# Gated delta layer: moving the query-key products with the decay from ahead of the first solver step to behind the second

### Which function is being tuned?

```python
def step(S, inp):                      # gated delta rule, 256 steps, 16 heads, 128 x 128 state
    qt, kt, vt, gt, bt = inp
    S = S * jnp.exp(gt)[..., None, None]
    v_adj = (vt - jnp.einsum('bhk,bhkv->bhv', kt, S)) * bt[..., None]
    S = S + kt[..., None] * v_adj[..., None, :]
    o = jnp.einsum('bhk,bhkv->bhv', qt, S)
    return (S, o)
...
x = _layernorm(x + _L0_attn_ref(x, ...), axis=-1)          # the layer of the change
x = _layernorm(x + _L0_xattn_ref(x, ctx_512, ...), axis=-1)
x = _layernorm(x + _L0_ffn_ref(x, ...), axis=-1)
```

### Which lines change?

The stage `at` leaves the end of the list's first part, where it stood behind `ksqs` and ahead of the projections, `solve0` of the second chunk and `jac` 0. It is put behind `jac` 1 and `solve1` of the second chunk, ahead of a GpSimd mask and one convolution tap. The instructions of the stage stay as they are, two of 128x512 for each of the four groups.

```diff
     order = [("pre",), ("z", 0), ("solve0", 0), ("kv",), ("silu_q",), ("squares",), ("krs",), ("z", 1), ("solve1", 0), ("decay", 0),
              ("solve2", 0), ("decay", 1), ("knorm",), ("ssq",), ("z", 2), ("state", 0), ("kht",), ("state", 1),
-             ("z", 3), ("kk",), ("ksqs",), ("at",)]
+             ("z", 3), ("kk",), ("ksqs",)]
...
     behind = {0: [("onorm", 0)], 1: [("solve1", 1)], 3: [("solve2", 1)], 5: [("outs",)], 6: [("osum",), ("ot", 0)],
               7: [("ot_gate", 0), ("onorm", 1)], 11: [("ot", 1)], 12: [("ot_gate", 1)]}
+    for n, stage in ((1, ("at",)),):
+        behind[n] = behind.get(n, []) + [stage]
```

### What does the profiler show before the change?

The page is one execution under the profiler, slowest core; times in us unless marked ns, Lnnn a source line. Parts: engine busy times, 40 slices in busy tenths (PEclk is TensorE's granted clock), DMA queues, the critical chain, the costliest instruction groups (busy, mean ns, idle before and its releaser), DMA issues. The chain is left out here.

```text
span 443.5 us, 7986 instructions; the slowest of 8 cores (435.0 to 443.5 us)
## 1 busy us (share of the span) xinstructions
PE 382.1 (86%) x3027; PEld 309.6 (70%) x3027; DVE 244.1 (55%) x464; ACT 240.0 (54%) x500; POOL 258.7 (58%) x224
## 2 busy tenths in 40 slices
PE   3587887989999899996879978785999999889993
PEld 3586886978669786694546853764888888665782
DVE  1553786287752877536445145652776555635544
ACT  3666355935349344592313441447876865645760
POOL 1556597759947599666370074294695955522432
PEclk9798899999999999997989999996999999999998
DMA  7995042000019000640000720899889758000001
GB/s 181 318 285 186 9 137 96 1 2 1 1 54 302 16 1 1 229 129 0 2 1 1 187 86 13 183 271 266 275 215 243 228 166 194 3 0 2 0 2 47
DMA packets 11702, 48.08 MB, mean 108 GB/s; under 512 B 1296, under 2 KB 1808, under 8 KB 9872
## 3 DMA queue, kind: packets, MB, share of 16 engines
q1 hardware_dynamic: 11664, 47.57, 37.5%
HBM read 47.04 MB, written 0.52 MB: 107 GB/s over the span
## 5 line engine op out<-in xcount | busy, mean ns | idle before, releaser
L585 PE MATMUL bank<-xh,w_high 128*128 128x256 f32 x192 | 62.9, 328 | 5.3 <-POOL w_low L1141 2.4
L1141 POOL TENSOR_TENSOR w_low<-wp,w_high 128x512 fp32r<-128x512 f32 x32 | 40.7, 1279 | 41.2 <-ACT w_high L863 41.2
L585 PE MATMUL bank<-xl,w_high 128*128 128x256 f32 x192 | 55.2, 288 | 0.0
L585 PE MATMUL bank<-xh,w_low 128*128 128x256 f32 x192 | 55.2, 287 | 0.0
L1641 POOL TENSOR_TENSOR rot<-rot 128x1024 f32<-128x1024 f32 (+1 forms) x16 | 29.5, 1849 | 33.6 <-DVE rot L1556 33.6
L585 PEld LDWEIGHTS bank<-xh,w_high 128*128 128x128 f32 x192 | 38.0, 198 | 7.6 <-issue 4.4
L585 PEld LDWEIGHTS bank<-xl,w_high 128*128 128x128 f32 x192 | 38.1, 199 | 1.2 <-issue 1.2
L585 PEld LDWEIGHTS bank<-xh,w_low 128*128 128x128 f32 x192 | 37.7, 196 | 0.0
L798 PE MATMUL bank<-wo,at 128*128 128x512 f32 x64 | 34.0, 635 | 1.0 <-DVE at L1105 1.0
L1177 POOL TENSOR_TENSOR mneg<-m,pack 128x512 f16<-128x512 f32 x24 | 27.3, 1162 | 0.0
L1015 DVE SCALAR_TENSOR_TENSOR yv<-bank,pack,yv 128x255 f32<-128x255 f32 (+2 forms) x48 | 22.8, 479 | 5.2 <-ACT yv L872 4.4
(11 more groups left out here) (261 smaller groups left out, 1169.6 us busy)
## 6 DMA issues: line engine op xcount, KB each, us to landing
wp<-in_W_qkv SPq DMA_DIRECT2D x8, 512.0 KB, 12.0
wp<-in_W_qkv SPq DMA_DIRECT2D x4, 1024.0 KB, 13.2
wz<-in_W_z SPq DMA_DIRECT2D x4, 1024.0 KB, 8.8
wo<-in_W_out SPq DMA_DIRECT2D x4, 1024.0 KB, 7.7
wkq<-in_w_kc_q SPq DMA_DIRECT2D x4, 768.0 KB, 11.0
wkv<-in_WgT SPq DMA_DIRECT2D x6, 512.0 KB, 8.3
wp<-in_WqT SPq DMA_DIRECT2D x6, 512.0 KB, 9.1
wkv<-in_WuT SPq DMA_DIRECT2D x5, 512.0 KB, 12.6
```

The source lines that it names most:

```text
L585: ins = pe.matmul(bank, w[:, k, :], x[:, k, :], start=(k == 0 and part == 0), stop=(k == DC - 1 and part == 2))
L1141: pool.tensor_tensor(wl[n % RING], raw_tile(n), wh[n % RING].bitcast(F32), ALU.subtract).then_inc(g_wl, 1)
```

### How fast was the old version?

| | before |
|---|---|
| median of 3 runs | 448.02 us (446.2 to 448.23) |
| the profiled execution's own time | 445.26 us |
| its span, slowest core | 443.5 us (cores: 435.0 to 443.5) |
| PE (TensorE) busy | 382.1 us, 86% |
| DVE (VectorE) busy | 244.1 us, 55% |
| ACT (ScalarE) busy | 240.0 us, 54% |
| POOL (GpSimd) busy | 258.7 us, 58% |
| granted TensorE clock, slowest core | 0.962 |

### What did the forecast say?

TensorE was taken as the busiest engine with little else to wait for. Group losses of 0.8 + 0.8 + 0.8 + 0.4 = 2.8 us, less about half a microsecond in GpSimd waits, gave 450.4 us, range 448.3 to 452.2.

### Faster or slower?

Slower: a run takes 0.66% more time than it did.

| | before | after |
|---|---|---|
| median | 448.01 us (7 runs) | 450.57 us (7 runs, 449.05 to 451.22) |
| ratio | | 1.0066, 95% interval 1.0046 to 1.0087 |
| the profiled execution's own time | 445.26 us | 451.22 us |
| its span, slowest core (all cores) | 443.5 us (435.0 to 443.5) | 449.4 us (440.9 to 449.4) |

The kernel became slower by 2.1 to 3.9 us. The two profiled executions lie 6.0 us apart, as that of before was a short one and that of after a long one of its kind. Runs in which one die was disturbed are left out of the ratios.

A forecast was written before the change was run, and what follows sets the result against it.

The forecast's parts named there:

- a half microsecond of catching up: Across the kernel: about half a microsecond of the 2.8 us loss should vanish in later waits for GpSimd.
- what the old place cost: Ahead of step 0's copy: TensorE waits 0.47 us at step 1, 1.01 in the last group, none in the first.
- the 1.95 us that I gave as the most: Waits at step 1 the move can free: 0.47 us in each of two groups, 1.01 us in the last.
- where it comes back: Behind step 1: the pair stands ahead of the copy of step 2, so step 3 starts later.
- 0.8 us for step 3 in each of the two middle groups: Second and third group: step 2's copy ends later, so step 3 starts 0.8 us later in each.
- 2.8 us in all: Solvers of all four groups: losses of 0.8, 0.8, 0.8 and 0.4 us, sum 2.8 us.
- as forecast: Last group's solver: 1.0 us freed and 1.2 to 1.5 us added, about 0.4 us lost.
- The strongest rival: All solvers: later copies catch up, only freed waits remain, about 446.1 us; chance of a faster kernel 0.06.

### Why was the prediction right on the total, and where a step missed?

The kernel takes 450.57 us, ratio 1.0066 (1.0046 to 1.0087). Forecast was 450.4 us, with slower as the likeliest outcome. The direction and the size held; the sum behind them had two terms too large, counted on a half microsecond of catching up that did not come, and lacked the clock. That the total fits so well is partly luck, as these errors offset each other.

**The main cause.** The pair of products was put on VectorE behind a subtraction that waits for TensorE. So the copy of solver step 2 comes late, and in the second and third group of heads TensorE stands empty for 1.59 us before step 3 instead of 0.39 us (0.55 instead of none in the first group, 2.01 instead of 0.81 in the last). That makes each solver late by itself, and in the two middle groups the granted clock falls behind the wait from 2.4 to 1.2 GHz, in fourteen of sixteen cases (eight cores, two groups, one execution). With the pair one place earlier, ahead of the subtraction, step 3 waited 0.77 us, the clock held in all sixteen, and the kernel took 447.11 us. With the late copy kept, but the wait filled with matmuls that nobody reads, the clock held in all sixteen, the stretches of the middle groups (from a group's first product with the decay to the end of its solver) fell from 26.6 and 26.3 to 25.2 us, and the kernel took 447.49 us. The same kind of matmuls in the kernel before left it at 448.4 us (ratio 1.0014), so they are not a gain by themselves at the counts used there.

**Right in the middle groups, loose in the last: what the old place cost.** I said that TensorE waits 0.47 us for the copy of step 0 in the middle groups and 1.01 us in the last, and that the move can free this much. The 1.01 us stand on five of the eight cores, and the other three waited 0.49 us. With the pair cut to 4 of its 128 columns at its old place the wait was gone, the copy of step 2 came 0.6 us sooner in group 3, and the kernel took 445.25 us, 1.8 to 3.7 us less than before; the 1.95 us that I gave as the most lie in that interval. Little of it stayed in the middle groups: their solvers ended 0.2 to 0.3 us sooner. In the last group, cores with about the same clock gained 0.3 to 1.2 us. Where the rest of the gain comes from stays open.

**Right: where it comes back.** I said that the pair stands ahead of the copy of step 2 and that step 3 pays. The trace after shows that queue and that wait.

**Mis-sized: 0.8 us for step 3 in each of the two middle groups, and so 2.8 us in all.** Step 2's copy came 0.57 us later behind the group's first product in group 3 (9.84 against 9.27 us): the pair adds about 1.2 us, and the old place had held that copy back by 0.6 and not 0.47 us. In stretches whose clock held, the whole solver grew by 0.5 to 0.6 us in groups 2 and 3 (25.2 against 24.6 or 24.7). In the last group it grew by 0.4 us (25.2 against 24.8, cores with a clock of 1.00 in both), as forecast. In group 1 the cores with a clock of 0.95 or 0.96 took 18.7 us before and 19.4 or 19.5 after, about 0.7 us more. Order alone comes to about 0.7 + 0.5 + 0.6 + 0.4 = 2.2 us.

**Missed: the clock.** The forecast took TensorE's speed as given. After the change all eight cores fell in group 2 and six in group 3, where none had fallen before. A group 3 whose clock fell to 0.93 or 0.94 took 26.2 to 26.6 us, and one whose clock held took 25.2 or 25.3: about 0.9 to 1.4 us more, up to about twice the order's part. In group 1 four cores fell behind step 3, where none had before, and took 21.5 us; the other four took 19.1 to 19.5. The last group went the other way: five cores had a fallen clock before and four after, mostly for a shorter time, and its median dropped from 26.8 to 25.9 us. After the change its falls begin about 7 us ahead of step 3, so the longer wait there (2.01 us) did not start them; only one core fell once more at the end of that wait. What shortened the falls was not tried. This gain hides part of what the clock cost in the other groups. I had read 0.39 us of wait as the only price of a late step and not asked what the longer wait does to the matmuls behind it. The clearest price of a lowered clock is from the kernel with a second pair added at the new place and nothing freed: in one execution, group 2 took 26.0 us on the core whose clock held and 27.9 to 28.0 us on those at 0.88, against 24.7 us before. What lowered it there is open, as most of those falls begin ahead of the new wait.

The Trainium skill, "TensorE: Matmul & The Clock Gate", section "A second HAM failure mode: psum-queue depth-cycling", tells of frequent short idle times between groups of matmuls that make the clock swing between its two levels and lose throughput. The trace of the middle groups agrees: 1.00, then 0.54 and 0.50 in the windows behind a wait of 1.59 us.

**Not seen: half a microsecond that vanishes in waits for GpSimd.** The stretches between the solvers have the same length before and after (26.3, 30.0, 30.0 us), and from the last solver to the end it is 214.5 and 214.7 us, so nothing was caught up there.

**The other side.** The strongest rival was that the copies catch up and only the freed waits remain, 446.1 us. They did not: VectorE had no idle time between the subtraction and the late copy, and step 3 began 0.05 us behind that copy's end. Where the pair ran in VectorE's idle time instead, ahead of the subtraction, the kernel was indeed faster than before (ratio 0.9974, 0.9953 to 0.9995).

**Open.** The split of the measured 2.6 us into order and clock is not exact. The stretches of the profiled executions grew by 4.3 us in the sum of medians, more than the medians of the times, as the profiled execution of before was a short one (445.26 us) and that of after a long one (451.22 us). The filled kernel came out at 447.49 us although its copies are as late as in the changed one; there the clock also held behind the last solver (213.3 us from there to the end, 214.7 in the changed kernel). How much of its gain over the changed kernel comes from there was not tried apart.

### What carries over to other kernels?

In an in-order queue, look at the operation in front of the new place: work put behind an operation that waits is late by that wait and its own time, and the same work one place earlier runs in the idle time (here 450.6 against 447.1 us). Price a new wait of TensorE not only by its length: read the granted clock in the windows behind it, since matmuls at the lower clock may cost twice what the wait does (here 0.9 to 1.4 us against 0.6). The length of the wait alone does not tell whether the clock falls, as the last group shows. And when busy time rises with no instruction more, look at the clock before anything else.

### What did the runs show of the hardware?

- The granted clock fell on all eight cores in group 2 behind an empty wait of 1.59 us, from 1.00 to 0.50, and was back at 1.00 about 7 us later on the slowest core (102 to 109 us). In group 3 the same wait was followed by a fall on six cores and by none on two.
- In the last group, which has no projections to run, TensorE waited 2.01 us at the same step, and seven of eight cores showed no fall behind it; on one a fall begins at the end of the wait. So the length of one wait does not decide alone.
- In the two kernels where the wait at the same place was 0.77 and 0.99 us (pair ahead of the subtraction, and one product of two moved) the clock stayed at 1.00 on all cores in groups 2 and 3, as it did where 1.25 us of the wait were filled with unread matmuls.
- The fall is not the same from core to core in one execution of one program: with the second pair, group 2 took 26.0 us on one core and 28.0 us on another. Without the change, in the kernel before with a few unread matmuls added, it still happened on two of sixteen such stretches of one execution.
